# Reordering the scores, the products and the first chunks of value weighing in an attention and gated feed-forward kernel

### What does this kernel compute?

```python
xn = layernorm(x)
q, k, v = split(xn @ Wqkv.T + bqkv)                 # heads of 64
attn = softmax(mask + 64**-0.5 * q @ k.T)           # 4 x 4 for each column and head
s = (attn @ v) @ Wproj.T + bproj
logits = xn @ sel_w.T + sel_b                       # 8 per output
comp = xn @ comp_w.T + comp_b                       # 8 candidates per output
g = silu(comp of the largest logit, per output)
out = x + s * g
```

### Which lines change?

The score matmuls are issued in the units of the next chunk (`scores_after`): those of chunk 3 stand behind units 2 to 5 of chunk 4, and those of chunks 4 and 5 behind units 2, 5, 8 and 11 of the next. In chunk 7 the keys are projected ahead of the queries, and its own scores stand behind its last two units. On VectorE the four sums of transformed tokens (`token_sums`, which stood between products 7 and 8) are split up: two behind product 11, one between the two halves of softmax 0 and one behind it; products 16 and 17 no longer stand ahead of the softmax's second half. The calls of `weigh_values` alternate with the products, and 10 instead of 12 of them stand ahead of the rounds, so that 22 instead of 20 run in the rounds. ScalarE's queue issues the output stores instead of SyncE's.

```diff
--- before.py
+++ after.py
@@ -38,9 +38,16 @@
 
     if c < 2:
         return tb * 6 + c * 3 + comp
+    if c == 7:
+        return 79 + (3 + tb, tb - 1, 7 + tb)[comp]
     return 24 + (c - 2) * 11 + (tb, 3 + tb, 7 + tb)[comp]
 
 
+def order_of(c):
+
+    return (1, 0, 2) if c == 7 else (0, 1, 2)
+
+
 def sel_step(oc, n, h):
 
     return oc * 14 + (n - 1) * 2 + h + 1
@@ -54,16 +61,11 @@
 def ffn_units(rnd):
 
     oc, p = rnd // 4, rnd % 4
-    if oc > 4:
-        return []
-    if p == 0:
-        return list(range(FIRST_FFN_UNIT + oc * 4, FIRST_FFN_UNIT + oc * 4 + 2))
-    if p == 3:
-        return list(range(FIRST_FFN_UNIT + oc * 4 + 2, FIRST_FFN_UNIT + oc * 4 + 4))
-    return []
-
-
-FIRST_FFN_UNIT = 12
+    first = FIRST_FFN_UNIT + oc * 4 + (2 if p == 3 else 0)
+    return [first, first + 1] if p in (0, 3) and first < 32 else []
+
+
+FIRST_FFN_UNIT = 10
 
 
 def build_program():
@@ -336,10 +338,6 @@
                     spread(e, j + 2)
         for u in range(16):
             load_residual(e, u)
-            if u >= 4:
-                store_unit(e, u - 4)
-        for u in range(12, 16):
-            store_unit(e, u)
         for i in range(4):
             e.wait_ge(o_done[i], 80 if i == 3 else 64)
 
@@ -377,6 +375,15 @@
                 mm = e.matmul(aux_bank(j // 16)[32 * g:32 * g + 32, :], Zr[:, 30 - 2 * i:62 - 2 * i],
                               pj[:, :, g * 128:(g + 1) * 128], start=(i == 0), stop=(i == 15))
             mm.then_inc(sc_pe, 1)
+
+        def scores_after(c, at):
+
+            if c == 2:
+                return [at - 3] if at >= 3 else []
+            if c == 7:
+                return ([], [24], [], [25], [], [26], [], [27], [], [28], [29, 30, 31])[at]
+            turns = (1, 2, 3, 4) if c == 4 else (1, 4, 7, 10) if c > 4 else (1, 3, 5, 7)
+            return [4 * c - 4 + turns.index(at)] if at in turns else []
 
         def select(oc, n, h, ps):
 
@@ -529,21 +536,16 @@
                 if tb < 3 and i in (1, 2, 4, 5):
                     tile_transposes(4 * tb + 4 + (1, 2, 4, 5).index(i))
         for c in range(2, NC):
-            for comp in range(3):
+            at = 0
+            for comp in order_of(c):
                 weight_wait(e, c * 3 + comp)
                 for tb in range(4):
-                    if (comp, tb) != (1, 0):
-                        qkv_matmuls(c, comp, tb)
-                    at = comp * 4 + tb
-                    if c == 2 and at >= 4:
-                        score_matmuls(at - 4)
-                    elif c == 3 and at < 8 and at % 2:
-                        score_matmuls(8 + at // 2)
-                    elif c > 3 and at == 0:
-                        score_matmuls(4 * c - 1)
-                    if c > 2 and at >= 9:
-                        score_matmuls(4 * c + at - 9)
-        score_matmuls(31)
+                    if (comp, tb) == (1, 0):
+                        continue
+                    qkv_matmuls(c, comp, tb)
+                    for j in scores_after(c, at):
+                        score_matmuls(j)
+                    at += 1
         for oc in range(NC):
             if oc == 0:
                 e.wait_ge(tx_ok, 4)
@@ -671,7 +673,7 @@
                 if c == 2 and comp == 0:
                     negate_base(0)
                 if c == 7:
-                    round_difference(comp)
+                    round_difference(order_of(c).index(comp))
         e.wait_ge(bd_ok, 1)
         e.wait_ge(sc_pe, 32)
         for r in range(NROUND):
@@ -698,6 +700,8 @@
                 negate_base(oc + 1)
         gate(7, 0)
         gate(7, 1)
+        for u in range(16):
+            store_unit(e, u)
 
 
 
@@ -724,19 +728,23 @@
             e.tensor_copy(out=xnT[:, :, t * 128:(t + 1) * 128],
                           in_=aux_bank(t).bitcast(BF16).rearrange("p (k b) -> p k b", k=KC)).then_inc(tr_out, 1)
 
-        def token_sums():
+        def token_sum(i):
 
             X11, X12 = xnT[:, 0:KH, 0:1024], xnT[:, 0:KH, 1024:2048]
             X21, X22 = xnT[:, KH:KC, 0:1024], xnT[:, KH:KC, 1024:2048]
-            e.wait_ge(xn_ok, NT)
-            e.wait_ge(tr_pe, NT)
-            e.wait_ge(tr_out, NT)
-            e.tensor_tensor(out=Tx[:, 0], in0=X12, in1=X11, op=ALU.subtract).then_inc(tx_ok, 1)
-            e.tensor_tensor(out=Tx[:, 2], in0=X22, in1=X12, op=ALU.subtract).then_inc(tx_ok, 1)
-            e.wait_ge(tx_ok, 2)
-            e.tensor_tensor(out=Tx[:, 1], in0=Tx[:, 2], in1=X11, op=ALU.add).then_inc(tx_ok, 1)
-            e.wait_ge(tx_ok, 3)
-            e.tensor_tensor(out=Tx[:, 3], in0=X21, in1=Tx[:, 1], op=ALU.subtract).then_inc(tx_ok, 1)
+            if i == 0:
+                e.wait_ge(xn_ok, NT)
+                e.wait_ge(tr_pe, NT)
+                e.wait_ge(tr_out, NT)
+                e.tensor_tensor(out=Tx[:, 0], in0=X12, in1=X11, op=ALU.subtract).then_inc(tx_ok, 1)
+            elif i == 1:
+                e.tensor_tensor(out=Tx[:, 2], in0=X22, in1=X12, op=ALU.subtract).then_inc(tx_ok, 1)
+            elif i == 2:
+                e.wait_ge(tx_ok, 2)
+                e.tensor_tensor(out=Tx[:, 1], in0=Tx[:, 2], in1=X11, op=ALU.add).then_inc(tx_ok, 1)
+            else:
+                e.wait_ge(tx_ok, 3)
+                e.tensor_tensor(out=Tx[:, 3], in0=X21, in1=Tx[:, 1], op=ALU.subtract).then_inc(tx_ok, 1)
 
         def block_less(m):
 
@@ -748,7 +756,7 @@
             c, n = j // 4, j % 4
             if c >= 2:
                 e.wait_ge(kb_ok, c - 1)
-            e.wait_ge(qkv_out, qkv_unit(c, 1, 3) + 1)
+            e.wait_ge(qkv_out, max(qkv_unit(c, 0, 3), qkv_unit(c, 1, 3)) + 1)
             if j >= 2:
                 e.wait_ge(sc_pe, j - 1)
             q_n = qk[:, c % 3, 0, n * 512:(n + 1) * 512].unsqueeze(1).broadcast_to((128, NSEQ, 512))
@@ -922,24 +930,29 @@
                         in1=sel_b[:, :, 0:1].broadcast_to((128, 8, 8)), op=ALU.subtract).then_inc(bd_ok, 1)
         for m in range(1, 4):
             block_less(m)
-        for j in range(8):
+        for j in range(12):
             products(j)
-        token_sums()
-        for j in range(8, 16):
+        token_sum(0)
+        token_sum(1)
+        for j in range(12, 16):
             products(j)
         softmax_head(0)
-        products(16)
-        products(17)
+        token_sum(2)
         softmax_tail(0)
-        products(18)
-        products(19)
-        for c in range(5, NC):
-            for j in range(4 * (c - 5), 4 * (c - 5) + 4):
-                weigh_values(j, 0)
-            if c == 7:
-                combine(0)
-            for j in range(4 * c, 4 * c + 4):
-                products(j)
+        token_sum(3)
+        for c in range(4, 7):
+            products(4 * c)
+            products(4 * c + 1)
+            weigh_values(4 * c - 16, 0)
+            products(4 * c + 2)
+            weigh_values(4 * c - 15, 0)
+            products(4 * c + 3)
+            if c < 6:
+                weigh_values(4 * c - 14, 0)
+                weigh_values(4 * c - 13, 0)
+        combine(0)
+        for j in range(28, 32):
+            products(j)
         softmax_head(1)
         for r in range(NROUND):
             oc, p = r // 4, r % 4
```

### What did one profiled run look like?

One profiled execution on the slowest core, in us unless ns is written; L12 is line 12 of the kernel. 1 busy time (PEld: TensorE's weight loads), 2 busy tenths in 40 slices (PEclk: granted clock), 3 DMA queues, 4 the chain that ended last, 5 costly groups with the idle time before them and its releaser, 6 DMA issues.

```text
span 1060.9 us, 14510 instructions; the slowest of 8 cores (1056.5 to 1060.9 us)
## 1 busy us (share of the span) xinstructions
PE 1014.4 (96%) x4816; PEld 456.5 (43%) x4816; DVE 764.6 (72%) x804; ACT 351.1 (33%) x389; POOL 103.8 (10%) x163
## 2 busy tenths in 40 slices
PE   3898995999999999999999999999999999999998
PEld 1443341444444444444444444444444444444443
DVE  5656427877778878877877788786776677577676
ACT  3643341353323422432333243224323332421200
POOL 2010000110111011111001110111111011100100
PEclk9999997999999999999999999999999999999999
DMA  9634235876447544854564575555444344542297
GB/s 241 178 39 92 31 57 120 183 181 145 100 99 168 124 103 109 177 130 100 125 139 112 107 159 120 110 105 123 101 99 100 80 119 100 103 101 75 46 281 268
DMA packets 44647, 131.30 MB, mean 124 GB/s; under 512 B 6432, under 2 KB 6560, under 8 KB 44576
## 3 DMA queue, kind: packets, MB, share of 16 engines
q0 software_dynamic: 21888, 54.54, 31.7%
q1 hardware_dynamic: 22688, 75.85, 23.2%
HBM read 117.52 MB, written 8.65 MB: 119 GB/s over the span
## 4 chain that ended last, share of the span: by engine, by line
PE 89%; DMA 5%; DVE 3%; issue 2%; SPq 0%; POOL 0%; ACT 0%; DVEq 0%; ACTq 0%; POOLq 0%
PE slot L406 36%; PE slot L388 36%; PE slot L367 10%; PE slot L515 5%; DMA ring<-w 2%; DMA abuf<-scr 2%; PE slot L377 1%; DMA xt<-x 1%; DVE P2q L791 1%; DMA scr<-Aw 1%; DVE prod L755 0%; DVE T1q L795 0%; PE slot L355 0%; POOL ring L988 0%; DVE Tx L737 0%
## 5 line engine op out<-in xcount | busy, mean ns | idle before, releaser
L388 PE MATMUL slot<-xnT,ring 128*128 128x512 bf16 x1792 | 405.0, 379 | 0.0
L388 PEld LDWEIGHTS slot<-xnT,ring 128*128 128x128 bf16 x1792 | 175.3, 98 | 211.4
L876 DVE SCALAR_TENSOR_TENSOR mask<-slot,bd,Mx 128x1024 uint16<-128x1024 f32 x96 | 123.0, 1282 | 113.4 <-PE slot L388 113.3
L406 PE MATMUL slot<-Tx,comb 128*128 128x512 bf16 x768 | 174.9, 379 | 0.0
L367 PE MATMUL slot<-xnT,ring 128*128 128x512 bf16 x576 | 136.7, 390 | 9.0 <-DVE xnT L724 8.1
L891 DVE COPY_PREDICATED Fg<-mask,Cb 128x1024 bf16<-128x1024 uint16 x112 | 134.0, 1221 | 4.5 <-DVE Cb L845 4.5
L406 PE MATMUL slot<-xnT,ring 128*128 128x512 bf16 x512 | 115.7, 379 | 0.4 <-ACT vA L576 0.4
L406 PEld LDWEIGHTS slot<-Tx,comb 128*128 128x128 bf16 x768 | 75.1, 98 | 90.6
L880 DVE SCALAR_TENSOR_TENSOR Mx<-slot,bd,Mx 128x1024 f32<-128x1024 f32 x80 | 102.7, 1284 | 8.7 <-DVE mask L876 0.5
L988 POOL DMA_DIRECT2D ring<-w x96 | 52.1, 552 | 565.6 <-PE slot L406 384.1
L367 PEld LDWEIGHTS slot<-xnT,ring 128*128 128x128 bf16 x576 | 54.7, 100 | 79.0 <-issue 23.0
(11 more groups left out here) (75 smaller groups left out, 740.5 us busy)
## 6 DMA issues: line engine op xcount, KB each, us to landing
stage<-stage SPq DMA_DIRECT2D x56, 512.0 KB, 4.2
stage<-ws POOLq DMA_DIRECT2D x56, 512.0 KB, 7.1
ring<-w POOLq DMA_DIRECT2D x96, 256.0 KB, 5.5
abuf<-scr SPq DMA_DIRECT2D x64, 256.0 KB, 4.7
xt<-x SPq DMA_DIRECT2D x16, 512.0 KB, 9.4
out<-Tx SPq DMA_DIRECT2D x15, 512.0 KB, 7.3
stage<-xf SPq DMA_DIRECT2D x9, 512.0 KB, 9.2
stage<-ws SPq DMA_DIRECT2D x8, 512.0 KB, 5.1
```

Source lines behind the costliest of these rows:

```text
L388: mm = e.matmul(ps[:, q * 512:(q + 1) * 512], difference(d)[:, k, :], xnT[:, k, tok:tok + 512], start=(k == 0), stop=(k == KC - 1))
L406: mm = e.matmul(ps[:, q * 512:(q + 1) * 512], stat[:, k, :], mov[:, k, q * 512:(q + 1) * 512], start=(first and k == 0), stop=(k == KH - 1 ...
L876: e.scalar_tensor_tensor(out=mask[:, h, :], in0=ps[:], scalar=bd[:, col:col + 1], in1=Mx[:, h, :], op0=ALU.add, op1=ALU.is_gt).then_inc(ma ...
```

### How fast was the old version?

| what | value |
|---|---|
| median of 3 runs | 1063.4 us (1062.98 to 1064.75) |
| the profiled execution's own time | 1062.42 us |
| its span on the slowest core | 1060.9 us (cores 1056.5 to 1060.9) |
| TensorE (PE) busy | 1014.4 us, 96% |
| VectorE (DVE) busy | 764.6 us, 72% |
| ScalarE (ACT) busy | 351.1 us, 33% |
| TensorE waiting for VectorE's products (L755), ahead of L377 | 17.1 us in 3 waits, the longest 12.4 us |
| TensorE waiting in the rounds and the output projection | 0.4 us, once, at their start |
| first matmul of the feed-forward rounds (L406) | at 227.05 us |
| first matmul of the output projection (L515) | at 1000.75 us |

### Did it help?

The kernel now needs 1.8% less time.

The changed kernel took 1045.28 us (median of four runs) beside 1063.97 us of the kernel before on the same chip: a ratio of 0.982, 95% interval 0.9801 to 0.984. The forecast was 1045, in a range of 1041.5 to 1049.5.

What follows compares the result with a forecast made beforehand. TensorE, busy 96% of the span, sets the end; only its projection losses can be won. 1063.4 - 21.5 + 5 = 1047 us by the waits, 1044 by the rounds' start; 1045 us taken, range 1041.5 to 1049.5.

Steps and rivals of the forecast that it cites:

- The clock: TensorE's projections: about 4 us of slow matmuls behind the old waits, about 1 us behind the new ones.
- The 5 us that the forecast allowed for all new losses: Projections: some 3 us of new wait at product 20, about 1 at the last product, about 1 of slow matmuls.
- The first wait: TensorE's 3.94 us wait for product 8, behind token sums of about 2.3 us each, goes as product 8 precedes them.
- The second wait: TensorE's 12.42 us wait for product 20 behind value weighing: product ready about 167, turn about 164, some 3 us left.
- the last one, at score 31: TensorE's wait for the last product ahead of the rounds: adds about 1 us.
- the sum: Whole kernel: 1063.4 - 21.5 + 5 = 1047 us by the waits, 1044 by the start of the rounds; 1045 taken.
- the explanation given ahead of the run: Weighings in groups, chunks 4 to 6: harmful only if starting late or if twelve must fit; 1 to 4 us more.
- The slower case: Chunks 5, 6 and 7: alternation makes each wait 11.3 us for returning weights, slow matmuls behind; about 1080 us.
- The rounds: Begin near 208 instead of 227.05 us; two more weighings hit a VectorE with spare time and cost nothing.
- The stores: Output stores at the end: they already left directly behind their data; a different issuer changes a few tenths of a us.

### Why was the prediction right?

**The main cause.** TensorE stopped waiting for VectorE's products in the projections of chunks 3 to 7. A product here is VectorE's product of queries and keys, and a score the small matmuls by which TensorE takes it up; there are 32 of each, in one order on both engines. VectorE now makes the critical products earlier, and TensorE comes to their scores later. On one core (core 7 of the profiles) its waits for products fell from 17.1 to 3.0 us, and the rounds began 18.9 us sooner (227.05 to 208.11 us), which is the whole gain of that core (1060.9 to 1042.0 us).

**The clock.** The prediction put about 4 us on matmuls at the lower of the clock's two levels behind the waits. The same stretch had 109.83 us of busy TensorE at a mean granted clock of 0.93 before and 105.36 us at 1.00 after: 4.5 us. It had allowed 1 us of slow matmuls behind the new waits. On this core there were none, behind a wait of 1.77 us; on the slowest core of the changed kernel's profile, 1.7 us were lost behind a wait of 1.87 us. That the cost was there on one core and not on another was not foreseen. The 5 us that the forecast allowed for all new losses were 3.05 us on the first core and about 4.8 us on the other.

**The first wait.** The forecast was that score 8 would stop waiting 3.94 us once the four sums of transformed tokens no longer stood ahead of product 8. With those sums put back, a wait of 3.94 us returned and the kernel took 1049.94 us, some 6 us more: the wait with its slow matmuls behind.

**The second wait.** The forecast had the softmax end near 137 us, the first weighing of values start near 150 us and product 18 be ready near 155 us. Measured were 137.6, 149.80 and 154.3 us (153.07 with 1.22 us of length). The old wait of 12.42 us at score 20 was to shrink to 3 us and was 1.77 us, the last one, at score 31, was put at 1 us and was 1.28 us. VectorE executes in its queue's order; the Trainium skill says so too, in "TensorE: Matmul & The Clock Gate", section "Architectural detail: the array is 16× 32×32, not 1× 128×128" (ScalarE and VectorE are strict first-in, first-out queues), and the traces agree: product 18 had its operands (the queries and keys that product 16 used at 139.72 us, and the buffer that score 16 gave back at 145.2 us), and still started at 153.07 us, directly behind the weighing that had waited until 149.80 us for its weights.

**What the sum did not say** is which part of the change earns the second wait's share. It named the softmax and took the new turns of the scores and the alternation of weighings with products as given. The runs show that none of the three can be left out:

- with the scores alone back at their old turns, the kernel took 1062.39 us, a ratio to the kernel before of 0.9995: all of the gain gone. VectorE's new order puts products behind weighings, and at the old turns those come too late, by 7.78 us at score 18 and less at others.
- with VectorE's old order from the softmax on, its 12 instead of 10 weighings ahead of the rounds included, 1069.85 us, slower than before (1.0058), as three groups of four weighings each hold up a score for 7 to 8 us.
- with the softmax's second half alone back behind products 16 and 17, 1053.86 us, some 8 us more: one wait of 5.40 us on the profiled core and 2.4 us of slow matmuls.
- with the weighings in groups alone, 1058.31 us, some 13 us more. Here the explanation given ahead of the run failed (it allowed 1 to 4 us). Score 24 waited 6.5 us, as its product stood behind a weighing whose weights took 10.01 us to return, while two loads of 512 KB were under way. Weights came back as late in the changed kernel on one core, where no score waited for what stood behind them. Whether those loads made the transfer slow is not shown. The groups also held back SyncE's copies, which cost TensorE 0.9 to 3.2 us in the first round on three of the eight cores.

The effects do not add up (6 us for the sums of transformed tokens, 8 for the softmax, 13 for the groups, 19 for the turns and 25 for VectorE's old order, against a gain of 19), because the parts depend on one another: each sets when a product is ready or when it is due.

**The slower case** that the prediction named, every later chunk waiting for returning weights, did not come. The longest wait for a product on any core of the changed kernel was 1.9 us. A case like it was near, though: with VectorE's old order and the new turns there were waits of 8.03, 7.58 and 7.03 us, and VectorE had idled 6.4, 6.3 and 0.3 us for weights in the groups of weighings ahead of them.

**The rounds.** Two more weighings in them were to cost nothing. The rounds took 773.55 us after 773.54 us.

**The stores.** A different issuer was to change a few tenths. With the stores back on SyncE the kernel took 1044.08 us, a ratio of 0.9822 beside 0.982: no difference. The last operation of VectorE ends 2.5 us before the span does in both kernels. The Trainium skill states the rule, in "DMA: Bandwidth & Descriptors", section "Issuing engines are not separate DMA queues": transfers run on the same 16 engines whoever starts them, and only the issuing time is saved. The run agrees: SyncE's issuing took 0.34 us for a store and 0.38 us for a load, in a cycle of 3.45 us per unit, and does not stand in the chain that ended last from the start of the output projection on.

### What carries over to other kernels?

Where one in-order queue serves two consumers, write down for each piece when it is ready and when the other engine's queue comes to it; moving the producer or the consumer alone can earn nothing or lose, as here (a ratio of 0.9995 with the producer's order alone moved, 1.0058 with the consumer's turns and the token sums moved, 0.982 with all). Put long side work between the pieces that are soon due, in lengths below the slack; here a group of four weighings ahead of the first product of a chunk cost a wait of 7 to 8 us. Start the work with a round trip through memory as early as its data allows, and look at what else is in transfer when it returns.

### What did the runs show of the hardware?

- A wait of TensorE costs more than its length when the clock falls with it, and its length alone did not tell whether it would. Behind a wait of 12.42 us 8 matmuls took 3.60 instead of 1.90 us, behind one of 3.94 us 16 took 5.04 instead of 3.63 us. Behind a wait of 2.23 us, with the scores at their old turns, 24 matmuls took 6.69 us on one core and 5.35 us, the full speed, on another. In the changed kernel a wait of 1.87 us on one core was followed by 1.7 us of loss and one of 1.77 us on another by none; with the stores put back, neither was one of 2.05 us.
- The transfers of attention weights (256 KB each) took 5.2 us (median of four) in one stretch of the changed kernel, and 9.0 to 9.1 us where two accumulating loads of 512 KB, issued from another queue, had just begun. Four of them at once took 7.6 us without such loads. No run told the two influences apart.
- With all eight cores at work, and TensorE busy 96% of the span on the profiled one, the granted clock was 0.998 to 1.000 on every core of the changed kernel's profile.
